# A decoder layer on one core: a new written-out order of all five engines, new PSUM homes, residuals always in SBUF

### Which function is being tuned?

```python
def attn(x, W_q, W_kv, W_o):
    q = (x @ W_q.T).reshape(B, S, H, hd)
    kv = (x @ W_kv.T).reshape(B, S, H, hd)
    qf = l2_normalize_complex(fft(q))
    kvf = cumsum(l2_normalize_complex(fft(kv)), axis=1)
    return ifft(qf * kvf).real.reshape(B, S, D) @ W_o.T

def xattn(q, k, v):                 # 16 heads of 16
    scores = where(causal, einsum('bhqd,bhkd->bhqk', q, k) / sqrt(hd), -10000.0)
    return einsum('bhqk,bhkd->bhqd', softmax(scores), v)

def ffn(x, weight, variation):
    x_q = ternary_quantize(x, 0.33, 0.5)
    w = ternary_quantize(weight, 0.2, 0.6) + variation
    return einsum('bsd,od->bso', x_q, w)

x = layernorm(x + attn(x, W_q, W_kv, W_o))
x = layernorm(x + xattn(x, ctx, ctx))
x = layernorm(x + ffn(x, weight, variation))
```

### What was edited?

The lists of all five engines are written anew: the same steps stand in another order, with the waits that the new order needs. The bank tables are new. The table that held some residuals and attention results in PSUM is gone, so that these always lie in SBUF. The copy of one attention output that VectorE did (batch 14) is on ScalarE, VectorE takes eight of the final results instead of six, and one more transpose of the ternary input is done by DMA instead of TensorE. SyncE issues the loads in another order. Of the lists only the beginnings are shown: SyncE's, TensorE's and VectorE's.

```diff
-KV = 6
-
 SHARE, STEP = 9, 13
 TOP, LEAK = 60, 3
 
-
-XR, X1R, RING = 6, 6, 2
-
-
-PROJ = (6, 1, 3, 0, 6, 5, 1, 6, 0, 4, 1, 2, 1, 2, 1, 3)
-CUM = (7, 1, 7, 2, 0, 4, 1, 1, 2, 4, 0, 4, 0, 4, 7, 3)
-YT = (4, 4, 4, 0, 2, 2, 3, 2, 7, 0, 2, 6, 3, 0, 7, 4)
-ATT = (3, 7, 3, 7, 7, 6, 2, 6, 6, 5, 3, 5, 6, 7, 5, 3)
-X1BT = (7, 6, 6, 6, 6, 6, 6, 6, 6, 6, 6, 6, 6, 6, 6, 6)
-X1T = (3, 6, 3, 7, 2, 6, 0, 5, 5, 0, 1, 0, 4, 1, 2, 2)
-XQT = (1, 1, 1, 1, 1, 1, 1, 1, 1, 1, 2, 2, 3, 2, 2, 2)
-FFN = (4, 2, 7, 7, 1, 7, 1, 6, 6, 0, 1, 3, 3, 2, 4, 6)
-OUT = (7, 0, 5, 6, 5, 0, 2, 6, 2, 6, 7, 4, 3, 4, 6, 5)
-
-
-IN_PSUM = ((0, 0, 0, 0, 0, 0, 0, 0, 0, 0, 0, 0, 0, 0, 0, 0),
-           (0, 0, 0, 0, 0, 0, 0, 0, 0, 0, 0, 0, 0, 1, 1, 1),
-           (0, 0, 0, 0, 0, 0, 0, 0, 0, 0, 1, 0, 1, 0, 1, 1))
-
-APPROX = ((2, 5, 7, 3), (7, 6, 3, 5), (0, 6, 3, 5), (4, 5, 6, 7), (6, 5, 0, 3), (4, 3, 5, 7),
-          (4, 3, 5, 7), (5, 2, 7, 4), (1, 4, 5, 0), (6, 3, 7, 4), (5, 1, 3, 4), (6, 5, 4, 0),
-          (2, 3, 7, 5), (3, 5, 6, 2), (6, 1, 7, 2), (1, 4, 0, 6))
-SCORES = ((1, 5, 4, 2), (0, 3, 5, 1), (0, 6, 4, 5), (7, 0, 4, 3), (5, 0, 3, 7), (6, 4, 3, 0),
-          (6, 2, 5, 7), (6, 7, 2, 0), (0, 5, 3, 1), (1, 2, 5, 0), (3, 7, 1, 6), (2, 0, 4, 1),
-          (1, 5, 0, 3), (5, 0, 3, 4), (5, 2, 7, 1), (1, 5, 3, 7))
+RING, XR, X1R, KV, X1B, RES = 2, 6, 6, 6, 2, 2
+
+FOLD_KV, FOLD_Q, FOLD_OUT = (0, 1), (0, 2), 3
+PROJ = (1, 0, 2, 4, 3, 5, 2, 6, 3, 5, 6, 1, 7, 5, 2, 4)
+CUM = (1, 1, 1, 4, 3, 7, 4, 1, 7, 0, 1, 1, 7, 3, 0, 4)
+YT = (0, 4, 1, 2, 0, 6, 6, 3, 2, 5, 6, 1, 2, 2, 2, 0)
+ATT = (0, 0, 4, 2, 5, 1, 0, 5, 2, 4, 6, 2, 2, 3, 3, 3)
+X1T = (1, 4, 2, 3, 0, 4, 3, 6, 5, 4, 5, 2, 2, 1, 4, 0)
+XQT = (0, 0, 0, 7, 0, 0, 0, 0, 0, 0, 0, 0, 5, 6, 5, 6)
+FFN = (0, 0, 3, 7, 1, 3, 6, 5, 7, 1, 5, 5, 5, 6, 5, 6)
+OUT = (6, 0, 6, 2, 0, 7, 7, 6, 1, 4, 7, 0, 5, 5, 6, 1)
+APPROX = ((5, 3, 1, 0), (1, 3, 0, 4), (7, 0, 5, 2), (5, 3, 7, 4), (0, 4, 6, 2), (6, 3, 5, 4),
+          (3, 1, 6, 0), (6, 3, 5, 1), (0, 1, 5, 4), (4, 6, 2, 0), (3, 6, 7, 5), (1, 2, 7, 6),
+          (4, 5, 7, 1), (4, 3, 6, 1), (0, 3, 5, 4), (1, 7, 3, 0))
+SCORES = ((1, 7, 2, 0), (0, 4, 3, 2), (3, 2, 4, 5), (4, 2, 3, 5), (1, 6, 0, 3), (5, 1, 6, 0),
+          (5, 1, 3, 0), (2, 6, 7, 3), (7, 5, 0, 1), (7, 2, 3, 4), (0, 2, 5, 3), (4, 2, 0, 6),
+          (6, 3, 2, 1), (6, 3, 2, 1), (7, 4, 6, 3), (0, 7, 1, 3))
...
         def residual(n, i):
-            if IN_PSUM[i][n]:
-                return pv(n)[:, :, 0:HD] if i == 1 else heads(p[(ATT, None, FFN)[i][n]][:, 0:DIM])
-            return heads((r1, r2, r3)[i][n % len((r1, r2, r3)[i])][:])
+            return heads((r1, r2, r3)[i][n % RING][:])
 
         def attention(n):
-            return pv(n)[:, :, 0:HD] if IN_PSUM[1][n] else heads(att[n % RING][:])
+            return heads(att[n % RING][:])
 
...
             sp.dma_start(first_s[:], kv_dft).then_inc(in_first, 16)
+            sp.dma_start(ident_s[:], ident).then_inc(in_ident, 16)
             load_xT(0)
+            load_vals(5)
             sp.dma_start(wq_s[1][:], w_q[1]).then_inc(in_q[1], 16)
+            load_xT(2)
+            sp.dma_start(fw_s[:], ffn_wT).then_inc(in_fw, 16)
+            load_vals(1)
+            sp.dma_start(woT_s[:], w_oT).then_inc(in_wo, 16)
             load_xT(1)
-            load_xT(2)
-            sp.dma_start(idftT_s[:], idftT).then_inc(in_out, 16)
+            load_vals(3)
+            load_vals(0)
             sp.dma_start(pairs_s[:], pairs).then_inc(in_pairs, 16)
             load_xT(3)
+            sp.dma_start(idftT_s[:], idftT).then_inc(in_idft, 16)
+            load_vals(2)
+            sp.dma_start(upto_s[:], upto).then_inc(in_upto, 16)
+            load_x(5)
+            sp.dma_start(fv_s[:], ffn_vT).then_inc(in_fv, 16)
+            load_x(1)
             load_xT(4)
-            sp.dma_start(ident_s[:], ident).then_inc(in_ident, 16)
-            sp.dma_start(upto_s[:], upto).then_inc(in_upto, 16)
-            sp.dma_start(fv_s[:], ffn_vT).then_inc(in_ffn, 16)
+            sp.wait_ge(proj, 2)
+            load_xT(8)
+            load_keys(3)
+            load_keys(4)
             load_x(0)
-            load_x(1)
-            sp.dma_start(woT_s[:], w_oT).then_inc(in_out, 16)
-            load_xT(5)
-            sp.dma_start(fw_s[:], ffn_wT).then_inc(in_ffn, 16)
-            load_keys(0)
-            sp.wait_ge(proj, 1)
-            load_xT(6)
-            sp.wait_ge(proj, 2)
+            sp.wait_ge(proj, 3)
             load_xT(7)
-            sp.wait_ge(proj, 3)
-            load_xT(8)
-            load_vals(0)
-            load_vals(1)
             load_x(2)
             load_x(3)
+            load_xT(5)
+            load_keys(0)
+            load_keys(5)
+            sp.wait_ge(proj, 4)
+            load_xT(9)
             load_keys(1)
...
-            busy(4, 5)
+            busy(0, 5)
             pe.wait_ge(in_first, 16)
             fold_kv(0)
             pe.wait_ge(in_kv, 16)
             fold_kv(1)
             pe.wait_ge(in_q[0], 16)
+            pe.wait_ge(w_kv_ready[0], 1)
             fold_q(0)
             pe.wait_ge(in_q[1], 16)
             fold_q(1)
             pe.wait_ge(xT_in[0], 16)
+            pe.wait_ge(w_kv_ready[1], 1)
             project_kv_first(0)
             project_q_first(0)
+            pe.wait_ge(xT_in[2], 16)
+            project(2)
             pe.wait_ge(xT_in[1], 16)
             project(1)
-            pe.wait_ge(xT_in[2], 16)
-            project(2)
+            pe.wait_ge(in_wo, 16)
+            pe.wait_ge(in_idft, 16)
+            fold_out()
+            pe.wait_ge(in_upto, 16)
+            pe.wait_ge(normed, 1)
+            cumulate(0)
             pe.wait_ge(xT_in[3], 16)
             project(3)
-            pe.wait_ge(normed, 1)
-            pe.wait_ge(in_upto, 16)
-            cumulate(0)
+            pe.wait_ge(w_out_ready, 1)
             pe.wait_ge(xT_in[4], 16)
             project(4)
-            pe.wait_ge(in_out, 32)
-            fold_out()
             pe.wait_ge(y_done, 1)
+            pe.wait_ge(normed, 2)
             transpose_y(0)
-            pe.wait_ge(normed, 2)
             cumulate(1)
-            pe.wait_ge(normed, 3)
+            pe.wait_ge(xT_in[5], 16)
+            project(5)
+            pe.wait_ge(straight, 2)
             cumulate(2)
             pe.wait_ge(yT_copied, 1)
             attend(0)
...
-            def copy_outT(n):
-
-                nc.vector.tensor_copy(outT_s[n % RING][:], p_out(n)).then_inc(outT_copied_dve, 1)
-
...
+            dve.wait_ge(in_fw, 16)
+            ffn_high()
+            dve.wait_ge(ffn_seq, 1)
+            ffn_sign()
             dve.wait_ge(squared, 1)
             sum_squares(0)
             dve.wait_ge(rsA_squared, 1)
             half_step(0)
-            dve.wait_ge(squared, 2)
-            sum_squares(1)
             dve.wait_ge(half_done, 1)
             refine_norms(0)
             dve.wait_ge(rnA_done, 1)
             unit_vectors(0)
+            sum_squares(2)
             dve.wait_ge(squared, 3)
-            sum_squares(2)
-            dve.wait_ge(rsA_squared, 2)
+            sum_squares(1)
+            dve.wait_ge(cum, 1)
+            cross_products(0)
+            dve.wait_ge(in_fv, 16)
+            ffn_sum()
+            straight_products(0)
+            dve.wait_ge(rsA_squared, 3)
             half_step(1)
             dve.wait_ge(half_done, 2)
             refine_norms(1)
-            dve.wait_ge(cum, 1)
-            cross_products(0)
-            straight_products(0)
-            dve.wait_ge(rsA_squared, 3)
+            dve.wait_ge(rnA_done, 2)
+            unit_vectors(1)
+            dve.wait_ge(squared, 4)
+            sum_squares(3)
             half_step(2)
-            dve.wait_ge(rnA_done, 2)
-            sum_squares(3)
-            unit_vectors(1)
             dve.wait_ge(half_done, 3)
             refine_norms(2)
             dve.wait_ge(rnA_done, 3)
             unit_vectors(2)
+            dve.wait_ge(cum, 2)
+            cross_products(1)
             dve.wait_ge(squared, 5)
             sum_squares(4)
-            dve.wait_ge(cum, 2)
             straight_products(1)
+            dve.wait_ge(rsA_squared, 4)
+            half_step(3)
+            dve.wait_ge(half_done, 4)
+            refine_norms(3)
+            dve.wait_ge(rnA_done, 4)
+            unit_vectors(3)
             dve.wait_ge(cum, 3)
             straight_products(2)
-            dve.wait_ge(in_ffn, 32)
-            ffn_high()
+            cross_products(2)
+            dve.wait_ge(x_in[0], 16)
             dve.wait_ge(attended, 1)
-            dve.wait_ge(x_in[0], 16)
             add_attention(0)
```

More of the change, by code:

```diff
@@ L157, in decoder_layer @@
[L157 to L164, removed]
@@ L181, in decoder_layer @@
[L181 to L189, removed]
@@ L190, in decoder_layer @@
-        exps = [sem(f"exps{i}") for i in range(4)]
-        masked = [sem(f"masked{i}") for i in range(4)]
-        pv_done = [sem(f"pv_done{i}") for i in range(4)]
-        mask_go = sem("mask_go")
```

(242 more changed lines are left out.)

2256 lines of the change are left out of this document (1045 added, 1211 removed).

### Where does the old version spend its time?

One profiled execution on the slowest core, in us unless ns is written; L12 is line 12 of the kernel. 1 busy time (PEld: TensorE's weight loads), 2 busy tenths in 40 slices (PEclk: granted clock), 3 DMA queues, 4 the chain that ended last, 5 costly groups with the idle time before them and its releaser, 6 DMA issues.

```text
span 150.8 us, 4766 instructions
## 1 busy us (share of the span) xinstructions
PE 134.4 (89%) x1737; PEld 91.3 (61%) x1737; DVE 132.4 (88%) x421; ACT 115.8 (77%) x319; POOL 100.6 (67%) x212
## 2 busy tenths in 40 slices
PE   6999999999997999999999989998998988996440
PEld 1955747465763547775685756775676766664230
DVE  0228999999988899998999999999999999999972
ACT  3245656767894587979998999979999899978940
POOL 4020262518854657758889789799989899998542
PEclk9999999999999999999999999999999999999997
DMA  4889944150279305542283137856576962102222
GB/s 145 242 266 325 286 166 110 38 137 2 56 204 208 99 0 152 151 137 58 58 238 91 35 63 152 261 127 179 120 236 108 125 172 57 35 4 70 76 71 70
DMA packets 24713, 19.33 MB, mean 128 GB/s; under 512 B 13169, under 2 KB 20209, under 8 KB 24689
## 3 DMA queue, kind: packets, MB, share of 16 engines
q1 hardware_dynamic: 24400, 18.76, 47.3%
q10 hardware_dynamic: 288, 0.26, 0.5%
HBM read 14.16 MB, written 2.10 MB: 108 GB/s over the span
## 4 chain that ended last, share of the span: by engine, by line
PE 50%; DVE 18%; POOL 13%; ACT 9%; issue 6%; DMA 2%; POOLq 0%
PE banks L839 11%; DVE x L2131 7%; PE banks L886 6%; PE banks L859 6%; PE banks L893 6%; POOL probs L419 5%; ACT probs L1486 4%; PE banks L845 4%; PE banks L913 4%; POOL rstd L413 4%; PE banks L876 3%; PE banks L900 3%; POOL ve L408 2%; PE banks L869 2%; PE banks L800 2%
## 5 line engine op out<-in xcount | busy, mean ns | idle before, releaser
L419 POOL TENSOR_SCALAR_AFFINE_SELECT probs<-probs 128x512 f32<-128x512 f32 x64 | 41.1, 661 | 8.0 <-ACT probs L1486 7.4
L2131 DVE TENSOR_REDUCE x<-banks 128x4 f32<-128x512 f32 x64 | 41.7, 679 | 2.2 <-PE banks L869 2.1
L1486 ACT ACTIVATE probs<-banks 128x512 f32<-128x512 f32 x64 | 34.9, 602 | 3.9 <-PE banks L886 3.6
L413 POOL TENSOR_TENSOR rstd<-ve,power 128x1 f32<-128x1 f32 x48 | 27.8, 583 | 2.8
L839 PE MATMUL banks<-w_in,xT_s 128*128 128x512 f32 x60 | 28.4, 601 | 0.0
L1504 ACT ACTIVATE dev<-r,neg 128x256 f32<-128x256 f32 x41 | 21.0, 515 | 2.4 <-DVE neg L2104 2.4
L893 PE MATMUL banks<-probs,vals 128*32 128x128 f32 x512 | 19.5, 278 | 0.7 <-ACT probs L1486 0.3
L886 PE MATMUL banks<-x1T,keys 32*128 32x128 f32 x512 | 18.8, 283 | 1.1 <-ACT yT_s L1474 0.4
L886 PEld LDWEIGHTS banks<-x1T,keys 32*128 32x128 f32 x512 | 15.7, 186 | 5.8 <-DVE x L2131 2.3
L408 POOL TENSOR_SCALAR ve<-spread 128x1 f32<-128x1 f32 x48 | 10.2, 213 | 13.1 <-ACT dev L1504 9.9
L859 PE MATMUL banks<-w_out,yT_s 128*128 128x256 f32 x64 | 17.1, 389 | 0.0
(11 more groups left out here) (87 smaller groups left out, 254.1 us busy)
## 6 DMA issues: line engine op xcount, KB each, us to landing
keys<-ctxK SPq DMA_DIRECT2D x16, 256.0 KB, 4.1
vals<-ctxV SPq DMA_DIRECT2D x16, 256.0 KB, 3.6
xT_s<-xT SPq DMA_DIRECT2D x16, 128.0 KB, 3.2
x_s<-x SPq DMA_DIRECT2D x16, 128.0 KB, 3.3
out<-res SPq DMA_DIRECT2D x16, 128.0 KB, 2.5
fv_s<-ffn_vT SPq DMA_DIRECT2D x1, 256.0 KB, 3.7
woT_s<-w_oT SPq DMA_DIRECT2D x1, 256.0 KB, 4.1
fw_s<-ffn_wT SPq DMA_DIRECT2D x1, 256.0 KB, 4.8
```

Source lines behind the costliest of these rows:

```text
L413: nc.gpsimd.tensor_tensor(rstd[i][n % RING][:], ve[i][n % RING][:], power[:], ALU.pow).then_inc(rstd_done[i], 1)
L419: nc.gpsimd.affine_select(out=part, in_=part, compare_op=ALU.is_ge, fill=0.0, base=0, pattern=[[0, GH], [1, TOK]], channel_multiplier=-1). ...
L1486: nc.scalar.activation(probs[n % RING][:, c, :, :].rearrange("p g q -> p (g q)"), p[SCORES[n][c]][:], ACT.Exp, scale=HD ** -0.5).then_inc( ...
L2131: nc.vector.tensor_reduce(x1[n % X1R][:, c::GH, HD], p[APPROX[n][c]][:].rearrange("p (h k) -> p h k", h=GH), AX.X, ALU.max, negate=True).t ...
```

### What were the times without the change?

| what | us |
|---|---|
| median of 3 runs | 151.88 (151.87 to 153.0) |
| profiled execution, span | 150.8 |
| TensorE matmuls, busy | 134.4 (89%) |
| VectorE, busy | 132.4 (88%) |
| ScalarE, busy | 115.8 (77%) |
| GpSimd, busy | 100.6 (67%) |
| DMA, 19.33 MB | mean 128 GB/s |

### Faster or slower?

Run time went up by 3.0%.

The changed kernel took 157.1 us (median of 4 executions, 156.11 to 158.91) beside 152.44 us (151.87 to 153.43) for the kernel before on the same chip: a ratio of 1.0302, with a 95% interval of 1.0212 to 1.0391. It is slower, and outside the range of the forecast. Some executions run longer at a lowered clock, the profiled one of this first comparison among them, so every ratio leaves such executions out, while the medians are over all of them. The loss is best put at 2%, some 3 us.

The account below looks back on a forecast made before the run. The prediction took two engines as close to full, VectorE working 132.4 us of 150.8 us. Gains of 1.2 us at the start and 0.8 us in the middle, 2.0 us together, went with a forecast of 150.0 us, range 147.5 to 154.5.

Parts of the forecast that it names:

- Two steps that split the feed-forward weight: VectorE's start, ahead of the first sum of squares: 0.54 and 0.68 us of work fill idle time, gaining 1.2 us.
- VectorE's idle time in the middle: Between 40 and 60 us, 2.0 us idle; there and in stretches behind, better order gains perhaps 0.8 us, a guess.
- The optional steps: Steps that change engine, few and short: one copy leaves VectorE, two results come; put at nothing.
- the residuals in SBUF: Residuals held in SBUF instead of PSUM, said to touch a few tokens only; put at nothing.
- the order of loads: At the start, against the gain: 3.1 MB there at about 13.3 us, 5.1 MB at about 20 instead of 11.
- the strongest other way: TensorE stalls on late loads, first attention product ends near 22 us, VectorE's gap stays unfilled: 154 us; slower by over 1%: 0.32.
- The sum: Whole kernel: 1.2 us at the start and 0.8 us in the middle, together 2.0 us or 1.3% faster.

### Why was the prediction wrong?

The main cause of the measured outcome, as far as a run shows one: the new list of TensorE comes to two feed-forward products before their ternary input has landed. The products of batches 7 and 10 wait for a DMA transposition that was issued only 2 to 3 us earlier, TensorE works through its list in its fixed order, and in the profiled execution it stands 1.70 and 1.65 us; everything behind stands with it. With these two waits taken out (the products read the identity, and the ternary inputs have buffers of their own) the changed kernel took 155.51 us instead of 156.39 us on the same chip, a loss of 1.1% instead of 2.0%, and none of six executions was as long as the shortest of the changed kernel. With all eleven such waits taken out the loss was 1.0%, and the same edit in the kernel before made no change clear of noise (0.9956, interval 0.9903 to 1.0008). The landing of transposed inputs in the new order is thus between a third of the loss (by the medians, 0.88 of 2.83 us) and half of it (by the ratios). In the trace TensorE's idle time ahead of these matmuls that such a landing ended grew from nothing to 3.7 us. The rest, some 1.1%, is located but not settled.

**Two steps that split the feed-forward weight fill idle time at the start: 1.2 us gained.** The filling came, the gain did not. They ran at 8.36 and 8.81 us, inside VectorE's idle time, and took 0.42 and 0.69 us. But the first sum of squares began at 10.37 us instead of 9.14, and VectorE was busy 6.30 us of the first 16 us, before 6.33. What was moved in was paid for by what came later, and no net idle time was filled.

**VectorE's idle time in the middle could give 0.8 us, a guess.** The idle time went, 2.0 us between 40 and 60 us down to 0.23, and it bought nothing. At 110 us VectorE had been busy 98.39 us instead of 95.99 and had done 296 instructions instead of 299. The step read busy time as progress; it was the same work in more busy time. Most of that is not longer instructions: over the whole span their durations add up to 162.1 us instead of 161.4, but they overlap by 27.0 us instead of 29.0.

**The optional steps and the residuals in SBUF cost nothing.** For the three attention residuals that moved (batches 13 to 15) this held: their addition took 0.41 to 0.43 us with an operand in PSUM and takes 0.42 us without. What the sum had no term for is that other steps got slower in their new places. Of the 13 additions whose operands lay in SBUF in both kernels, six now take 0.48 to 0.86 us, each of them started while GpSimd was masking; before, three took 0.55 to 0.69 us. Two conversions of the weight take 786 and 845 ns instead of 412 and 408. That is 1.9 us together, for the most part made up elsewhere, as by the copy that left VectorE. How much of it reaches the end was not tried.

**Against it, the order of loads; the strongest other way was a stall of TensorE on late loads, with the first attention product ending near 22 us and a time of 154 us.** The time of the product came, its reason did not: it began at 20.75 us instead of 17.71 and ended near 22, but TensorE, busy throughout from 16 us on, did not stall on loads for it. The loads came faster than put: by the rates after, 3.1 MB are there at 11.6 us and 5.1 MB at 17.3 us (estimates), where the forecast had 13.3 us and about 20 (by its own rows nearer 21), and the sixth projection waited only 0.23 us for its input, with a weight load. The product is late because the sixth projection stands ahead of it. So it is luck that this side comes nearer to the measured time. With the query weight back at its old place, which closed the first gap, the kernel took 156.31 us beside 156.38 us, and with the waits for the transposed inputs gone too, 155.43 us beside 155.51 us with only two of those waits out. What that move brought at the start was not worth anything at the end. The late product itself was not tried.

**The sum, 2.0 us faster.** The step that failed is what the sum was taken over: VectorE's idle time and the first 20 us. It has no term for the stretch from 110 to 140 us, where all four engines lose together, nor for what each new position in TensorE's list waits for. So the waits for transposed inputs stood at nothing, and two of them took 0.88 of the 2.83 us loss (by the medians); the gain of 2.0 us did not come at all. The diff did say that one more ternary input goes by DMA and that TensorE's order is new. The trace before had the prices: 0.29 us for a transposition on TensorE and 0.38 us for ScalarE's copy of it, 2.3 to 3.6 us from issue to landing for one by DMA, and 5.8 us between issue and use of batch 7.

The Trainium skill has the price of the exchange (VectorE: DVE Perf Modes, section "The three transpose paths"): a 128x128 bf16 transposition takes 390 ns on TensorE and 1309 ns by DMA. The traces, with two such blocks at a time, agree in direction: 0.29 us on TensorE, which is less than the skill's figure for one block, and 2.3 to 4.6 us to the landing by DMA, with the issuing queue held for 1.17 us as a rule. The Trainium skill's rule for hiding it (DMA: Bandwidth & Descriptors, section "Rules for kernel authors") is to issue early and to wait late; the trace bears it out with 5.8 us from issue to use and no wait before, 3.0 us and a wait of 1.70 us after.

What stays open. With the waits of batches 7 and 10 gone, ScalarE and GpSimd between 110 and 120 us are still 1.3 and 1.2 us short of the kernel before, and the approximate scores of batch 7, with which attention begins for that batch, come at 84.48 us (84.05 in the changed kernel) instead of 79.71. The end hangs on GpSimd's last four masks: from their end to the start of the last result it is 11.2 us in the kernel before (136.83 to 148.02), in the changed one (140.56 to 151.72) and in the one with all eleven waits taken out (138.83 to 149.99). The masks come late because the attention branch runs late in the new order, or because VectorE's instructions overlap less and some take longer; no run tells these apart. The chain of work that ended last leans to VectorE: it runs over TensorE for 50% of the span and over VectorE for 18% before, for 12% and 49% in the changed kernel, and for 8% and 44% with the two waits gone. That is no proof, as no run changed VectorE's list alone.

### What carries over to other kernels?

Where an engine's order is written out, read a new order position by position: for each step, how long after the issue of its last input does the engine arrive, and how long does that input take to land. Here two products came 2 to 3 us behind a transposition that can take 4.6 us, which made a third to a half of a 2% loss. A better-filled VectorE made no gain: its instruction count by 110 us had not grown, so read that count beside the busy time. Moving one such wait away can show nothing, as other waits take the time up; take away all that are suspected, and run the same edit in the kernel before as a control.

### What did the runs show of the hardware?

**Two kinds of VectorE operations on SBUF alone took longer while GpSimd masked.** VectorE's timeline of the changed kernel, then GpSimd's:

```profile
37.35 0.79 DVE L2045 TENSOR_SCALAR w_ffn<-f_sum 128x512 bf16<-128x512 f32 x1
...
71.92 0.86 DVE L2111 SCALAR_TENSOR_TENSOR r<-att,x 128x256 f32<-128x256 f32 x1
...
79.10 0.41 DVE L2111 SCALAR_TENSOR_TENSOR r<-att,x 128x256 f32<-128x256 f32 x1
```

```profile
36.62 2.00 POOL L416 TENSOR_SCALAR_AFFINE_SELECT probs<-probs 128x512 f32<-128x512 f32 x3
...
70.70 2.57 POOL L416 TENSOR_SCALAR_AFFINE_SELECT probs<-probs 128x512 f32<-128x512 f32 x4
```

An addition of the same form takes 0.86 us inside a run of masks and 0.41 us at 79.10 us, where GpSimd does nothing; the conversion takes 0.79 us under masks and 0.41 us in the kernel before, without one. The Trainium skill (SBUF — State Buffer, section "Who interferes with whom") says that an instruction of VectorE with two inputs in SBUF contends with one of GpSimd that reads SBUF, and that conversions can as well. The rows agree. In the changed kernel seven of the sixteen additions started while a mask ran, and each ended 0.26 to 0.30 us after that mask did: six took 0.48 to 0.86 us, and the one whose mask had only 0.13 us left took 0.43. The nine others took 0.41 to 0.42 us, whatever else GpSimd did. The three whose operand moved from PSUM to SBUF are among the nine: the move cost nothing here, as no mask ran when they started.

**The landing of one and the same DMA transposition varies.** From issue to landing the ternary inputs took 2.3 to 4.6 us in one execution of the changed kernel, and the wait of batch 10 was 1.65 us in one execution of it and 0.67 us in another. The slowest, 4.57 us, was issued behind two other transpositions, which held the queue for 2.77 us, and a load of values; in three other executions with the same order of issues it took 4.48 to 4.88 us, and with that load moved behind it 3.72 us (one execution).

**The clock fell once behind such a gap.** In the first profiled execution of the changed kernel TensorE stood 2.00 us, and the granted clock was 0.51 from 118 to 120 us (0.90 from 110 to 120 us, a mean of its two levels, 1.2 and 2.4 GHz):

```profile
117.91 1.35 PE L940 MATMUL banks<-w_ffn,xqT_s 128*128 128x256 bf16 x6 [2.00 <-DMA xqT_s<-xq]
```

The six products behind the gap took 1.35 us instead of 0.81. Behind gaps of 1.70 and 1.82 us in two other executions they took 0.81 and 0.82 us, at a granted clock of 1.00.
